# Second cross attention of a gated Flamingo block: both score halves of a tile in one block, padded value columns, and a reordered routing tail

**Profile.** One profiled execution on the slowest core, in us unless ns is written; L12 is line 12 of the kernel. 1 busy time (PEld: TensorE's weight loads), 2 busy tenths in 40 slices (PEclk: granted clock), 3 DMA queues, 4 the chain that ended last, 5 costly groups with the idle time before them and its releaser, 6 DMA issues.

```text
span 4224.8 us, 147350 instructions
## 1 busy us (share of the span) xinstructions
PE 4047.6 (96%) x50345; PEld 2794.5 (66%) x50345; DVE 3507.6 (83%) x7187; ACT 3012.7 (71%) x6848; POOL 2884.0 (68%) x3647
## 2 busy tenths in 40 slices
PE   5999998999999999999999999999999999899899
PEld 3777775666666666666666666666666666566565
DVE  4666667999889998899998999899999999577776
ACT  3555556888888888788887888788888888455422
POOL 2333337888878888788887888888888988465400
PEclk9999999999999999999999999999999999887899
DMA  3000001000000001000010001000010000000000
GB/s 90 8 6 7 6 4 48 10 8 9 24 21 9 8 9 33 14 7 10 13 32 9 9 9 29 18 7 10 7 36 10 10 7 8 18 13 11 6 10 10
DMA packets 162234, 64.89 MB, mean 15 GB/s; under 512 B 121557, under 2 KB 156129, under 8 KB 162017
## 3 DMA queue, kind: packets, MB, share of 16 engines
q1 hardware_dynamic: 162016, 62.05, 5.8%
HBM read 26.54 MB, written 2.10 MB: 7 GB/s over the span
## 4 chain that ended last, share of the span: by engine, by line
POOL 42%; PE 27%; issue 22%; DVE 5%; POOLq 2%; SPq 1%; ACT 1%; DVEq 0%; DMA 0%; ACTq 0%
POOL qn L650 11%; POOL qn L639 8%; POOL big L650 7%; POOL e L645 6%; POOL big L639 4%; PE pj L1623 3%; PE pp L1581 2%; PE sc L1883 2%; PE po L1596 2%; PE po L1907 2%; PE sc L1993 2%; PE pj L1615 2%; PE pj L1664 1%; POOL rstd L661 1%; PE po L1602 1%
## 5 line engine op out<-in xcount | busy, mean ns | idle before, releaser
L1690 PE MATMUL pj<-wqkv,xcT 128*128 128x512 f32 x1536 | 800.8, 603 | 17.8 <-issue 9.5
L650 POOL TENSOR_TENSOR qn<-qn,big 128x512 f32<-128x512 f32 x384 | 491.3, 1280 | 294.9 <-DVE big L1209 294.9
L862 ACT ACTIVATE big<-pj 128x512 f32<-128x512 f32 x768 | 474.0, 617 | 69.4 <-PE pj L1690 58.5
L1209 DVE TENSOR_TENSOR big<-pj,ropes 128x512 f32<-128x512 f32 x768 | 522.1, 680 | 0.0
L1215 DVE TENSOR_REDUCE ss<-big 128x8 f32<-128x512 f32 x768 | 515.5, 672 | 0.1
L650 POOL TENSOR_TENSOR big<-big 128x512 f32<-128x512 f32 x384 | 485.9, 1276 | 4.6 <-DVE big L1209 4.6
L1843 PEld LDWEIGHTS pp<-wo,oT 128*128 128x128 f32 x3072 | 357.3, 191 | 161.2 <-ACT oT L885 81.0
L645 POOL TENSOR_TENSOR e<-e,rc 128x512 f32<-128x512 f32 x384 | 401.0, 1044 | 54.4 <-DVE rc L1239 54.4
L639 POOL TENSOR_TENSOR qn<-qn,ny 128x512 f32<-128x512 f32 x384 | 397.3, 1045 | 7.5
L639 POOL TENSOR_TENSOR big<-big,ny 128x512 f32<-128x512 f32 x384 | 396.9, 1045 | 7.6
L1697 PE MATMUL pj<-wqkv,xcT 128*64 128x512 f32 x1536 | 394.8, 614 | 0.8 <-DVE big L1209 0.7
(11 more groups left out here) (320 smaller groups left out, 9976.5 us busy)
## 6 DMA issues: line engine op xcount, KB each, us to landing
wqkv<-in_L_ffn_Wqkv SPq DMA_DIRECT2D x18, 512.0 KB, 3.8
xsd<-Y SPq DMA_DIRECT2D x192, 32.0 KB
xsd<-Y SPq DMA_DIRECT2D x384, 15.8 KB
xsf<-Y SPq DMA_DIRECT2D x96, 64.0 KB
xsf<-Y SPq DMA_DIRECT2D x192, 31.5 KB
xsx<-Y SPq DMA_DIRECT2D x64, 64.0 KB, 1.8
xsx<-CT SPq DMA_DIRECT2D x64, 64.0 KB, 1.9
wo<-in_L_ffn_Wo SPq DMA_DIRECT2D x6, 512.0 KB, 4.4
```

The costliest lines, as they stand in the source:

```text
L650: nc.gpsimd.tensor_tensor(U[a.par][i], U[a.par][i], t2b[i % 2], ALU.add).then_inc(sem("d_add"), 1)
L862: nc.scalar.activation(sqb[i % 2], pj[i % 2][:, :], ACT.Square).then_inc(sem("d_sq"), 1)
L1209: nc.vector.tensor_tensor(t2v, swapped, sin, ALU.mult).then_inc(sem("d_r"), 1)
L1690: mm(pj[i % 2][:, :], xcT[:, a.par, :], wqkv[:, i * 512:i * 512 + 512], start=True, stop=True).then_inc(sem("d_ch"), 1)
```

**Timings so far.**

| of the page | value |
|---|---|
| TensorE matmul busy | 4047.6 us (96%) |
| VectorE busy | 3507.6 us (83%) |
| ScalarE busy | 3012.7 us (71%) |
| GpSimd busy | 2884.0 us (68%) |
| mean granted TensorE clock | 0.98 |

**Reference program.**

```python
def _L1_xattn_ref(x, cls, w_kv, w_q, w_la, w_proj, b_proj, att_weight):
    kv = (x @ w_kv).reshape(B, Nx, 2, H, D)        # 16 heads of 8
    k, v = kv[:, :, 0], kv[:, :, 1]                # by head
    q = (cls @ w_q).reshape(B, N, H, D)
    attn = softmax(einsum('bhnd,bhmd->bhnm', q, k) * SCALE)
    g = transpose(x @ w_la, (0, 2, 1))
    gate = 0.5 * mean(g) + 0.5 * max(g)
    attn2 = softmax(gate * attn)
    attn = w * attn2 + (1.0 - w) * attn
    out = einsum('bhnm,bhmd->bnhd', attn, v)
    return out @ w_proj + b_proj

def _L1_ffn_ref(x, gate_w, gate_bias, w1, w3, w2, sw1, sw3, sw2):
    scores = softmax(xt @ gate_w.T)
    _, idx = top_k(scores + gate_bias, 2)
    ...
    for e in range(8):
        gate_e = sum(where(idx == e, weights, 0.0))
        y = y + gate_e[:, None] * ((silu(xt @ w1[e].T) * (xt @ w3[e].T)) @ w2[e].T)
    z = silu(xt @ sw1.T) * (xt @ sw3.T) @ sw2.T
    return y + z
...
x = x + tanh(g_xattn[1]) * _L1_xattn_ref(ctx_1024, _layernorm(x), ...)
x = x + tanh(g_ffn[1]) * _L1_ffn_ref(_layernorm(x), ...)
```

**Patch.** Five things: (1) a head pair's values take 30 columns in place of 18, the last 12 of them zeros, so that a product of probabilities and values has 30 moving columns; (2) the scores of both halves of a tile are issued as one block of four matmuls, where they were two in one round and two at the start of the next; (3) waits on the scores count tiles in place of halves; (4) at the end VectorE normalises the last three tiles earlier, between groups of routing steps; (5) the first group's second expert is issued along with the first, before the turn of the last rows, and the last four tiles' routing moves into the first group.

```diff
@@ -245,12 +245,13 @@
-        l_vp = [bq[:, 2048 + 288 * i:2336 + 288 * i].rearrange("p (b k c) -> p b k c", b=BT, c=18) for i in range(4)]
-        l_vall = bq[:, 2048:2048 + 4 * 288]
-        l_ones = l_vall.rearrange("p (x c) -> p x c", c=18)
+        WV = 30
+        l_vall = bq[:, 2048:2048 + 4 * 16 * WV]
+        l_vp = [l_vall[:, 16 * WV * i:16 * WV * i + 16 * WV].rearrange("p (b k c) -> p b k c", b=BT, c=WV) for i in range(4)]
+        l_ones = l_vall.rearrange("p (x c) -> p x c", c=WV)
...
-        l_out = [po[i][:, 0:144].rearrange("p (k c) -> p k c", c=18) for i in range(2)]
+        l_out = [po[i][:, 0:8 * WV].rearrange("p (k c) -> p k c", c=WV) for i in range(2)]
...
@@ -1055,15 +1056,18 @@
-            act.wait_ge(sem("r_st"), ROUTE_STEPS + 2)
-            nc.scalar.activation(r_buf[0][:, FIRST:NT, :], r_buf[0][:, FIRST:NT, :], ACT.Exp).then_inc(sem("r_e"), 1)
...
+                    if known and ex == 2:
+                        act.wait_ge(sem("r_st"), ROUTE_STEPS + 2)
+                        nc.scalar.activation(r_buf[0][:, FIRST:NT, :], r_buf[0][:, FIRST:NT, :], ACT.Exp).then_inc(sem("r_e"), 1)
...
@@ -1412,7 +1416,9 @@
-                normalise(p[6])
+                ending = p[3] is None and p[6] is not None
+                if not ending:
+                    normalise(p[6])
...
-                for stage, (first, n) in ROUTED.items():
-                    if p[stage] and isinstance(p[stage].g, int) and p[stage].g == NT - 1:
-                        route(first, n)
+                if p[3] and isinstance(p[3].g, int) and p[3].g == NT - 1:
+                    normalise(p[5])
+                    route(0, 7)
+                if ending and p[4]:
+                    normalise(p[5])
+                    route(7, 10)
+                    normalise(p[4])
+                    route(10, ROUTE_STEPS)
...
-            ROUTED = {3: (0, 7), 4: (7, 15), 5: (15, ROUTE_STEPS)}
...
-            route_rest(0, 2)
-
...
-                        route_rest(2 + 2 * ex, 4 + 2 * ex)
+                        route_rest(2 * ex + (ex > 2), 2 * ex + 2 + (ex > 1))
@@ -1871,16 +1879,16 @@
-                def scores(tile, h):
-                    if tile:
-                        if h == 0:
-                            past(pe, "l_km", tile.g * 2 + 2)
-                        past(pe, "l_sb1", tile.g * 2 - 1 + h)
+                def scores(tile):
+                    if tile:
+                        past(pe, "l_km", tile.g * 2 + 2)
+                        past(pe, "l_sb1", tile.g * 2)
                         past_waits(pe, "went_on")
-                        r = slice(h * 64, h * 64 + 64)
-                        for bb in range(BT):
-                            q = slice(bb * 64, bb * 64 + 64)
-                            last = mm(sc[q, h * 512:h * 512 + 512], l_kq[tile.par % 2][r, 1, q], l_km[tile.par % 2][r, bb], start=True, stop=True)
+                        for h in range(2):
+                            r = slice(h * 64, h * 64 + 64)
+                            for bb in range(BT):
+                                q = slice(bb * 64, bb * 64 + 64)
+                                last = mm(sc[q, h * 512:h * 512 + 512], l_kq[tile.par % 2][r, 1, q], l_km[tile.par % 2][r, bb], start=True, stop=True)
                         last.then_inc(sem("l_s"), 1)
...
-                scores(p[2], 1)
                 values2(p[4], p[6])
...
                 values1(p[2], p[6])
-                scores(p[1], 0)
+                scores(p[1])
...
             up(0, True, 0)
+            up(0, True, 1)
             past(pe, "l_y", NT)
```

More of the change, by code:

```diff
@@ L272, in build @@
         w_turn = [pt_, pp]
-        l_gates, r_logits = po[0][:, 144:144 + L1H], po[0][:, 160:160 + NT * NE].rearrange("p (t x) -> p t x", x=NE)
-        r_rows = po[1][:, 144:144 + 2 * P]
+        l_gates, r_logits = po[0][:, 240:240 + L1H], po[0][:, 256:256 + NT * NE].rearrange("p (t x) -> p t x", x=NE)
+        r_rows = po[1][:, 240:240 + 2 * P]
         r_in = [xsd[:, i, :] for i in range(2)]
@@ L718, in key_rows_masked @@
                             past(pool, "l_kq", tile.g + 1)
-                            past(pool, "l_s", tile.g * 2 - 2)
+                            past(pool, "l_s", tile.g - 1)
                         kk = l_kq[i][:, 0, :].rearrange("p (b t) -> p b t", b=BT)
@@ L974, in keys_queries @@
                         past(act, "l_pj", tile.g + 1)
-                        past(act, "l_s", tile.g * 2 - 2)
+                        past(act, "l_s", tile.g - 1)
                         nc.scalar.copy(l_kq[tile.par % 2].rearrange("p a t -> p (a t)"), pj[0][:, 0:2 * P]).then_inc(sem("l_kq"), 1)
@@ L1057, in _, with m_group @@
             nc.scalar.copy(CT[:, NT - 2:NT, :].rearrange("p a t -> p (a t)"), r_rows).then_inc(sem("r_c"), 2)
-            act.wait_ge(sem("r_st"), ROUTE_STEPS + 2)
-            nc.scalar.activation(r_buf[0][:, FIRST:NT, :], r_buf[0][:, FIRST:NT, :], ACT.Exp).then_inc(sem("r_e"), 1)
-            with act.Fori(0, NM) as m:
+            def m_group(m, known):
                 for ex in range(NEX):
+                    if known and ex == 2:
+                        act.wait_ge(sem("r_st"), ROUTE_STEPS + 2)
+                        nc.scalar.activation(r_buf[0][:, FIRST:NT, :], r_buf[0][:, FIRST:NT, :], ACT.Exp).then_inc(sem("r_e"), 1)
                     act.wait_ge(sem("m_h"), m * NEX + (ex + 1))
@@ L1066, in _ @@
                     nc.scalar.activation(e[:, ex % 2, :], h_banks[ex % 2][0][:, :], ACT.Silu).then_inc(sem("m_silu"), 1)
+            m_group(0, True)
+            with act.Fori(0, NM - 1) as i:
+                m_group(i + 1, False)
         @block.vector
@@ L1336, in max1 @@
                     if tile:
-                        past(dve, "l_s", tile.g * 2 + (h + 1))
+                        past(dve, "l_s", tile.g + 1)
                         nc.vector.tensor_reduce(h8(mx, 0, h), by_head(sc[:, h * 512:h * 512 + 512]), AX, ALU.max).then_inc(sem("l_mx1"), 1)
@@ L2016, in m_group @@
                 for ex in range(NEX):
-                    if ex + 1 < NEX:
+                    if ex + 1 < NEX and (ex or not known):
                         up(m, known, ex + 1)
```

**Forecast.** TensorE at a lowered clock was taken to bound the second cross attention; 34 us from shorter rounds, 15 us from the clock and some 5 us at the end make about 53 us, so 4180 us, between 4150 and 4218.

**Effect.** Run time went down by 1.2%.

The changed kernel takes 4181.69 us (median of four, 4172.27 to 4188.48) against 4232.33 us before: a ratio of 0.9878, with a 95% interval of 0.9854 to 0.9902, 50.6 us less. The profiled execution took 4172.27 us, with a span of 4170.4 us.

The account below looks back on a forecast made before the run.

Parts of the forecast that it names:

- TensorE sets the pace there, at a lowered clock: Second cross attention: TensorE busy 98 of every 100 us at clock 0.85 and 0.80; some 29 rounds of 10.9 us.
- four quarters run side by side: Scores in the second cross attention: matmuls each use a quarter of the array, so the second half should be nearly free.
- 1.0 us off each round: Second cross attention: 1.0 us less a round at full clock, 1.2 us at unchanged clock; 29 rounds give 34 us.
- The next bound: Second cross attention: VectorE, at 8.0 us a round, almost level with TensorE's 8.2 us, becomes the next bound.
- the clock gives another 15 us: Second cross attention: a TensorE clock near 0.9 would give another 15 us beyond the shorter rounds.
- 12 more columns are almost free: Products of probabilities and values: weight loads set the 33 ns a record, so 12 more columns cost almost nothing.
- they may raise the clock: Products of probabilities and values: 12 more columns keep the array busier, which may raise TensorE's clock.
- the end gives 5 us: At the end, routing steps ahead of the last normalisation, 3996.55 to 4001.3 us, leave the path: some 5 us.
- The way to a slower kernel: TensorE idler, clock about 0.65, a round 12.6 us, 50 us more, end at 4280 us; chance of slower 0.09.

**Why the prediction was right in its time and wrong in its shares.**

The main cause of the 50.6 us is TensorE's clock. In the second cross attention it was granted at 0.85 and 0.80 between 3700 and 3900 us, and is granted at 0.98 and 1.00 now; and packing both halves of a tile's scores into one block is enough to raise it. With the packing undone and the padding undone, only the end reordered, the kernel took 4230.34 us at a clock of 0.80; with the packing put back, still without padding, it took 4180.43 us at 1.00 and 0.93. That is 49.9 us for the packing alone. The padding raises the clock too, by less: alone it gave 32.2 us, and beside the packing nothing.

1. **That TensorE sets the pace there, at a lowered clock: right.** It was busy 98 of 100 us and issued 1022 and 963 matmul records in 100 us, 15 to 20% fewer than at full clock (449 in 37.15 us). The 10.9 us a round that it took for the stretch is a little low: five loop bodies, twenty rounds, took 11.3 us a round.

2. **That four quarters run side by side: right.** Both halves take 1.09 us now, one took 1.07 us. But the step behind it, 1.0 us off each round, was mis-sized. At full clock a loop body of four rounds takes 37.0 us packed; with the halves apart four rounds took 38.5 us in the kernel before, and 38.6 us with padded values. That is 0.4 us a round, 12 us in 29 rounds and not 34. The prediction had set a round at full clock at 9.2 us (37.15 us for four is 9.3), from rounds at the end of the pipeline; in its middle it is 9.6 us. TensorE does a microsecond less work a round, and waits for ScalarE again: the second half's scores had covered the copy of the turned second probabilities, 0.59 us, and now TensorE stands 0.55 us ahead of the second product of values in nearly every round (25 times from 3660 to 3900 us). The next bound was sought at VectorE; it is this hand-over between TensorE and ScalarE.

3. **That the clock gives another 15 us: mis-sized the other way.** The packing's 49.9 us less 12 leave some 38 us to the clock. The records say the same. A round has 112 records; from 3640 to 3900 us the kernel with the end alone issued 2566, 11.35 us a round, and the packed kernel without padding 3030, 9.61 us a round. Against their loop bodies at full clock, 9.65 us a round (38.6 us for four with the halves apart) and 9.25, the low clock costs 1.70 us in the one and 0.36 us in the other: 1.34 us times 29 is 39 us. And so do the falls. Nine times between 3660 and 3930 us the clock before dropped to 1.2 GHz and stayed there ten us or more; a round with such a drop took 13.3 to 15.0 us, mostly some 13.9, where one without took 9.5, so nine lose some 40 us. After, it drops once, for three us.

4. **That 12 more columns are almost free: right, and that they may raise the clock: only without the packing.** The 32 records took 1.12 us with 30 columns and 1.11 us with 18. With the scores packed, 18, 24 and 30 columns took 4180.43, 4177.73 and 4181.69 us: no difference. With the halves apart, the padding alone took the kernel from 4230.34 to 4198.16 us, with three falls of the clock in place of ten. Each of the two holds most of the clock alone; together they are worth no more than the packing.

5. **That the end gives 5 us: right.** From the last scores to the experts' first product it is 38.6 us before, 33.8 us with the end alone and 33.2 us with all of the change, and from there to the end 216.2 us before and after. By the time of the whole kernel the end alone is not shown to gain: 4230.34 us for 4234.94 is within the noise.

6. **The way to a slower kernel: its condition came, its consequence did not.** TensorE did become idler, from 2% to 9% of the time, and its clock went up. The Trainium skill ("TensorE: Matmul & The Clock Gate", section "What's actually happening") says that a gate sets TensorE's clock by how busy it has been recently, at 1.2 or 2.4 GHz. The two levels are in the trace, where stretches of one microsecond are granted 0.50 or 1.00 but for those with a change in them; but by the profile's busy share the order is the other way round: 98% with a clock of 0.80, 91% with 1.00. So that share does not foretell the clock here; what the gate itself counts, no run shows.

The sum of the prediction, 53 us, came close by luck: an error of 22 us too much in one term and of 23 us too little in another cancelled. The clock of 0.9 behind the 15 us comes from no row; that the clock might rise was guessed from the padding, and it was the packing that raised it most.

What in the packing holds the clock is narrowed, not settled. With the two halves in the same round but apart by four transposes, the clock fell ten times, about as often as before, and the kernel took 4260.13 us. That run also waits 0.75 us in most rounds for the first probabilities, and so is not clean. With the halves packed and one of them computed a second time, the round at full clock was 9.9 us, longer than the 9.5 us with the halves apart, and the clock fell only twice (4214.54 us). So a short round is not needed, and an early issue was not enough. That the halves run side by side fits every one of these runs, but it is not shown to be the cause: the repeated half also gave TensorE more work in each round, and with the halves apart the padding alone held most of the clock (4198.16 us, three falls). How the chip comes to lower the clock where it does, at a round's first product of values and the scores behind it, no run here shows.

**What to carry to other kernels.**

Read the granted clock by stretch before the busy share: an engine that is busy 98% of the time may be at half speed for a third of it, as here for 98 of 270 us, and a change that seems to save work on it may act through the clock. Where a change packs work, look for what the removed work was hiding: half of the microsecond saved here came back as a wait for a copy. And undo the parts of a bundle one by one: of two parts that each raise the clock, the second was worth nothing.

**What was not expected of the hardware.**

- TensorE's clock fell nine times in 270 us while its matmuls ran almost without a gap, the longest wait of it in the stretch being 0.5 us, and each fall came at the same place of a round.
- Twelve columns more in a matmul of 128 rows by 64 columns cost nothing: 32 records of 18 columns took 1.11 us, 32 of 30 columns 1.12 us.
